# A fused attention and quantised-FFN block: constant rows of the ring written by VectorE in place instead of moved by DMA

**Profiler page.** The page is one execution under the profiler, slowest core; times in us unless marked ns, Lnnn a source line. Parts: engine busy times, 40 slices in busy tenths (PEclk is TensorE's granted clock), DMA queues, the critical chain, the costliest instruction groups (busy, mean ns, idle before and its releaser), DMA issues. The chain is left out here.

```text
span 795.3 us, 16998 instructions
## 1 busy us (share of the span) xinstructions
PE 626.0 (79%) x4808; PEld 336.3 (42%) x4808; DVE 491.4 (62%) x1245; ACT 436.6 (55%) x830; POOL 506.0 (64%) x769
## 2 busy tenths in 40 slices
PE   2276989698887979788788988778897988888962
PEld 1133445354444535444444544444453544444421
DVE  1176767576575758666575766657575766756522
ACT  2013848565564747646474765547475655655750
POOL 8223657848574775849377584947668485946673
PEclk9998989899898999989797988989799999999995
DMA  7213030312203031211303121130313122120000
GB/s 161 62 37 97 21 96 16 99 29 53 63 21 109 16 99 28 76 52 21 96 15 99 28 75 54 29 90 16 101 26 99 30 50 61 21 84 15 18 26 14
DMA packets 82387, 43.81 MB, mean 55 GB/s; under 512 B 29136, under 2 KB 82192, under 8 KB 82192
## 3 DMA queue, kind: packets, MB, share of 16 engines
q1 hardware_dynamic: 81216, 42.34, 19.6%
q10 hardware_dynamic: 1072, 0.27, 0.2%
HBM read 8.66 MB, written 4.19 MB: 16 GB/s over the span
## 5 line engine op out<-in xcount | busy, mean ns | idle before, releaser
L606 DVE TENSOR_REDUCE neg_max<-max_ps 128x1 f32<-128x352 f32 (+15 forms) x768 | 378.8, 527 | 239.5 <-PE max_ps L415 233.9
L526 ACT ACTIVATE probs<-score_ps 128x512 f32<-128x512 f32 x640 | 344.0, 599 | 224.4 <-PE score_ps L368 168.7
L794 POOL TENSOR_SCALAR_AFFINE_SELECT probs<-probs 128x512 f32<-128x512 f32 x256 | 275.4, 1092 | 200.3 <-ACT probs L526 200.2
L415 PE MATMUL max_ps<-k_max,q_rows 104*128 104x32 bf16 (+15 forms) x1024 | 249.7, 315 | 66.7 <-DMA q_rows<-q 50.9
L390 PE MATMUL pv_ps<-probs,v_ones 128*32 128x512 f32 (+3 forms) x2048 | 194.1, 476 | 56.6 <-POOL probs L794 42.1
L415 PEld LDWEIGHTS max_ps<-k_max,q_rows 104*128 104x128 bf16 x1024 | 126.8, 150 | 202.2 <-issue 102.5
L390 PEld LDWEIGHTS pv_ps<-probs,v_ones 128*32 128x32 f32 x2048 | 48.3, 112 | 125.0 <-POOL probs L794 56.6
L368 PE MATMUL score_ps<-q_rows,k_rows 107*128 107x512 bf16 x256 | 90.3, 396 | 0.3 <-ACT probs L526 0.3
L371 PE MATMUL score_ps<-q_rows,k_rows 107*128 107x384 bf16 x256 | 82.3, 341 | 0.5 <-ACT probs L526 0.5
L372 PE MATMUL score_ps<-q_rows,k_rows 107*128 107x128 bf16 x256 | 57.2, 224 | 0.0
L375 PE MATMUL score_ps<-q_rows,k_rows 107*128 107x256 bf16 x256 | 42.2, 289 | 9.2 <-issue 9.1
(11 more groups left out here) (88 smaller groups left out, 550.8 us busy)
## 6 DMA issues: line engine op xcount, KB each, us to landing
q_rows<-q SPq DMA_DIRECT2D x144, 128.0 KB
xa<-in_L_attn_x_dram SPq DMA_DIRECT2D x16, 256.0 KB, 4.1
xr<-in_L_attn_x_dram SPq DMA_DIRECT2D x16, 256.0 KB, 2.8
out_dram<-o_sb SPq DMA_DIRECT2D x16, 256.0 KB, 4.2
k_max<-kf SPq DMA_DIRECT2D x16, 144.0 KB
k_max<-kf SPq DMA_DIRECT2D x16, 108.0 KB
q_rows<-one_hot SPq DMA_DIRECT2D x3, 512.0 KB, 6.7
q_rows<-m_parts SPq DMA_DIRECT2D x96, 8.0 KB, 2.3
```

What stands on the lines that cost most here:

```text
L415: s = pe.matmul(max_ps[:, k % 3, n * width:n * width + width], half[:, i:8 * T:NTILE], k_max[ring][0:K_MAX, n64, PAIR * second:PAIR * seco ...
L526: act.activation(probs[kind][:, 512 * n:512 * n + 512], score_ps[:, (ring + chunk) % 3], ACT.Exp, scale=SCALE).then_inc(exp_done, 1)
L606: dve.tensor_reduce(neg_max[:, p, tiles[0]:tiles[0] + n], src, AX_X, ALU.max, negate=True).then_inc(max_done, 1)
L794: pool.affine_select(out=v, in_=v, compare_op=ALU.is_ge, fill=0.0, base=0, pattern=[[0, 4], [1, TQ], [TQ, 8]], channel_multiplier=-1).then ...
```

**Timings so far.**

- median of 3 runs: 800.64 us
- profiled execution, its time: 797.09 us
- its span: 795.3 us
- TensorE matmul busy: 626.0 us (79%)
- VectorE busy: 491.4 us (62%)
- ScalarE busy: 436.6 us (55%)
- Pool busy: 506.0 us (64%)
- granted TensorE clock, mean: 0.911

**Task.**

```python
# x: (16, 512, 128); 16 heads of 8; one key and one value head
x = x + attn(layernorm(x))
x = x + ffn(layernorm(x))
# attn
latent = x @ Wc_down                    # 128 -> 64
q = (latent @ Wq_up).reshape(B, T, 16, 8)
kv = latent @ Wkv_up;  k, v = kv[..., :8], kv[..., 8:]
att = softmax(where(causal, q . k / sqrt(8), -inf))
y = (att @ v).reshape(B, T, 128) @ Wc_proj
# ffn
scale = maximum(act_scale, 1e-5)
x_int = clip(round(x / scale), -127, 127)
out = (x_int * scale) @ (ternary_weight - 1).T + bias
```

**Modification.** VectorE writes the constant rows into the three buffers of the ring, set 0 at place (0, 3) of turn 0 and sets 1 and 2 at (7, 0) and (7, 1). Pool makes a 32 by 32 triangle in two copies. The six DMA transfers and the tiles they read are gone. SyncE and TensorE wait for the rows of the buffer that they are about to use.

```diff
-        one_hot = sb("one_hot", [PAIR, T], BF16)
-        above = sb("above", [PAIR, NPAIR, PITCH], BF16)
+        tri = sb("tri", [128, PAIR], BF16)
...
-                if isinstance(it, int) and it == 0:
-                    sp.wait_ge(pool_set, HOT_SET)
-                    for n in range(RING):
-                        sp.dma_start(q_rows[n][R_MASK:R_MASK + PAIR],
-                                     one_hot[:, :].rearrange("p (h t) -> p h t", h=1).broadcast_to([PAIR, H, T])).then_inc(hot_moved, 16)
-                    sp.wait_ge(pool_set, ABOVE_SET)
-                    for n in range(RING):
-                        sp.dma_start(k_max[n][R_MASK:R_MASK + PAIR], above[:, :, :]).then_inc(hot_moved, 16)
-                    sp.wait_ge(pool_set, POOL_SET)
-                    sp.wait_ge(hot_moved, 16 * N_HOT)
...
+                if isinstance(it, int) and 0 <= it < RING:
+                    sp.wait_ge(rows_set, (it + 1) * N_SET)
...
-                        pe.wait_ge(hot_moved, 16 * N_HOT)
                         pe.wait_ge(pool_set, POOL_SET)
+                    if slot == 0 and isinstance(it, int) and 0 <= it < RING:
+                        pe.wait_ge(rows_set, (it + 1) * N_SET)
...
+            def set_up_rows(n):
+                count = n * N_SET
+                hot = q_rows[n]
+                by_key = k_max[n][:, :, :].rearrange("p n c -> p (n c)")
+                step = PITCH + 2 * PAIR
+                for lo, hi in ((64, 96), (96, R_M)):
+                    tokens_32 = ident_b[lo:hi, R_MASK:R_M].rearrange("p (g b a) -> p a g b", g=1, a=TQ)
+                    dve.tensor_copy(hot[lo:hi, 0, :].rearrange("p (a g b) -> p a g b", a=TQ, b=PAIR // TQ),
+                                    tokens_32.broadcast_to([hi - lo, TQ, T // PAIR, PAIR // TQ])).then_inc(rows_set, 1)
+                    dve.memset(k_max[n][lo:hi, :, :], 0.0).then_inc(rows_set, 1)
+                    count += 2
+                    dve.wait_ge(rows_set, count)
+                    dve.tensor_copy(hot[lo:hi, 1:H, :], hot[lo:hi, 0:1, :].broadcast_to([hi - lo, H - 1, T])).then_inc(rows_set, 1)
+                    mask = tri[lo:hi, :].rearrange("p (n c) -> p n c", n=1)
+                    dve.tensor_copy(k_max[n][lo:hi, :, 0:PAIR], mask.broadcast_to([hi - lo, NPAIR, PAIR])).then_inc(rows_set, 1)
+                    dve.tensor_copy(by_key[lo:hi, 2 * PAIR:2 * PAIR + (NPAIR - 1) * step].rearrange(
+                        "p (n c) -> p n c", c=step)[:, :, 0:PAIR], mask.broadcast_to([hi - lo, NPAIR - 1, PAIR])).then_inc(rows_set, 1)
+                    dve.tensor_copy(k_max[n][lo:hi, NPAIR - 1, PITCH - PAIR:PITCH], tri[lo:hi, :]).then_inc(rows_set, 1)
+                    count += 4
+                dve.memset(k_rows[n][64:96, :], 0.0).then_inc(rows_set, 1)
+                dve.memset(k_rows[n][96:128, :], 1.0).then_inc(rows_set, 1)
+                count += 2
+                dve.wait_ge(rows_set, count)
+                dve.memset(k_rows[n][96:R_M, :], 0.0).then_inc(rows_set, 1)
...
+                    if isinstance(it, int) and it == FIRST_TURN and at == (0, 3):
+                        dve.wait_ge(pool_set, POOL_SET)
+                        set_up_rows(0)
+                    if isinstance(it, int) and it == 0 and at in ((7, 0), (7, 1)):
+                        set_up_rows(1 + at[1])
                     if isinstance(it, int) and it == FIRST_TURN and at == (8, 0):
                         dve.wait_ge(w_loaded, 16 * N_WEIGHTS)
                         dve.tensor_scalar(scale_sb[:, 1:2], scale_sb[:, 0:1], EPS, None, ALU.max).then_inc(dve_set, 1)
...
-            done(pool.memset(one_hot[:, :], 0.0))
-            keep(one_hot[:, :].rearrange("p (a g b) -> p a g b", a=TQ, b=PAIR // TQ), ALU.not_equal, 1.0, 0,
-                 [[1, TQ], [0, T // PAIR], [TQ, PAIR // TQ]], -1)
-            done(pool.memset(above[:, :, :], 0.0))
-            keep(above[:, :, 0:PAIR], ALU.is_ge, NEG, 0, [[0, NPAIR], [-1, PAIR]], 1)
-            for n in range(NPAIR):
-                at = 2 * PAIR * (n + 1)
-                keep(above[:, n, at:at + PAIR], ALU.is_ge, NEG, 0, [[-1, PAIR]], 1)
-            def set_up_rows():
-                for n in range(RING):
-                    done(pool.memset(k_rows[n][64:96, :], 0.0))
-                    done(pool.memset(k_rows[n][96:128, :], 0.0))
-                    keep(k_rows[n][96:128, :], ALU.is_ge, 1.0, R_M - 96 - 1, [[0, T]], -1)
+            for lo in (64, 96):
+                done(pool.memset(tri[lo:lo + 32, :], 0.0))
+                keep(tri[lo:lo + 32, :], ALU.is_ge, NEG, lo - R_MASK, [[-1, PAIR]], 1)
...
                         pool.wait_ge(ln1_step, 4)
-                        set_up_rows()
                         pool.wait_ge(w_loaded, 16 * N_WEIGHTS)
                         pool.wait_ge(dve_set, 3 * RING + 4)
```

More of the change, by code:

```diff
@@ L192, in program @@
         part_moved = sem("part_moved")
-        hot_moved = sem("hot_moved")
+        rows_set = sem("rows_set")
         x_loaded = sem("x_loaded")
@@ L233, in program @@
         PART_SET = 8
[L234 to L237, removed]
+        POOL_SET = PART_SET + 4
+        N_SET = 15
         N_SPLIT = 2 * PARTS - 1
@@ L584, in _ @@
             dve.wait_ge(dve_set, 3 * RING)
+            def set_up_rows(n):
[22 more added lines that the diff above has]
+                dve.memset(k_rows[n][96:R_M, :], 0.0).then_inc(rows_set, 1)
+                assert count + 1 == (n + 1) * N_SET
             def stats(src, st, tiles, signal):
@@ L730, in _ @@
             assert count[0] == PART_SET
-            done(pool.memset(one_hot[:, :], 0.0))
-            keep(one_hot[:, :].rearrange("p (a g b) -> p a g b", a=TQ, b=PAIR // TQ), ALU.not_equal, 1.0, 0,
-                 [[1, TQ], [0, T // PAIR], [TQ, PAIR // TQ]], -1)
-            assert count[0] == HOT_SET
-            done(pool.memset(above[:, :, :], 0.0))
-            keep(above[:, :, 0:PAIR], ALU.is_ge, NEG, 0, [[0, NPAIR], [-1, PAIR]], 1)
-            for n in range(NPAIR):
-                at = 2 * PAIR * (n + 1)
-                keep(above[:, n, at:at + PAIR], ALU.is_ge, NEG, 0, [[-1, PAIR]], 1)
-            assert count[0] == ABOVE_SET
-            def set_up_rows():
-                for n in range(RING):
-                    done(pool.memset(k_rows[n][64:96, :], 0.0))
-                    done(pool.memset(k_rows[n][96:128, :], 0.0))
-                    keep(k_rows[n][96:128, :], ALU.is_ge, 1.0, R_M - 96 - 1, [[0, T]], -1)
-                assert count[0] == POOL_SET
+            for lo in (64, 96):
+                done(pool.memset(tri[lo:lo + 32, :], 0.0))
+                keep(tri[lo:lo + 32, :], ALU.is_ge, NEG, lo - R_MASK, [[-1, PAIR]], 1)
+            assert count[0] == POOL_SET
             def small_ln(mv, ln, step, b, per, aggr):
```

**Predicted.** It took a serial chain filling the pipeline up to the first maxima product as the bound, TensorE after. Row writes delay k2 and that product by 35 us: 800.6 + 35 is 835 us, range 817 to 856.

**Effect.** The kernel now needs 4.8% more time.

| | before | after |
|---|---|---|
| median | 800.38 us (4 runs) | 838.82 us (4 runs, 837.3 to 842.47) |
| ratio to before | | 1.0484, 95% interval 1.044 to 1.0527 |
| profiled execution: span | 795.3 us | 837.2 us |
| VectorE / Pool busy | 491.4 / 506.0 us | 536.4 / 492.9 us |
| granted TensorE clock, mean | 0.911 | 0.899 |

A forecast was written before the change was run, and what follows sets the result against it.

The forecast's parts named there:

- The fill of the pipeline bounds this part, and a shift of the first maxima product shifts the end: Pipeline fill: a serial chain runs up to the first maxima product at 42.77 us; after that TensorE carries the time.
- Sets 1 and 2 stand ahead of the four instructions on the scale and the ternary weights, and Pool's k2 waits for those: VectorE and Pool, fill: sets 1 and 2 take 34 us, so k2 starts near 61.4 instead of 26.49, 35 us later.
- The early normalisation is real but lost behind set 0: First normalisation: can start 5.4 us before 15.26 us without Pool's one-hot and mask work, but VectorE's set 0 uses that up.
- The transfers of constants are worth nothing: Removed DMA transfers: they end long before anything needs them, so removing them gains nothing.
- One set takes 17 us: VectorE row writes: memset about 4.6 us, copy about 2.1, small copies about 1, twice, plus 1.6 for key rows.
- k_r starts at 22.5 us, held by VectorE's own order: Fill, VectorE: k_r would be ready at 16.2 us but starts behind set 0, at 22.5 instead of 21.63.
- With memsets twice as fast: Case on VectorE's rates: a set takes 12.5 us and the kernel 822 us.

**Why the prediction was right in its outcome, and where it missed.**

The main cause of the measured outcome: about 48 us of row writes on VectorE stand in the chain that fills the pipeline, and the first maxima product came at 80.23 us instead of 42.77. That is 37.5 of the 38.4 us between the medians (800.38 and 838.82). Set 0 made k_r 4.4 us later, sets 1 and 2 held Pool's first key split k2 for another 31.8 us, and from k2 to the first product it took 1.1 us more than before. The rest of set 0's 15.9 us runs in time in which the kernel before still waited for Pool's one-hot and mask work, and doesn't show.

- *The fill of the pipeline bounds this part, and a shift of the first maxima product shifts the end.* Right. The first maximum of VectorE came at 43.1 us before, 80.6 after, 62.4 with sets 1 and 2 behind the scale instructions, 67.7 with faster copies, 57.7 with the sets there and TensorE's wait of turn 0 dropped as well, and 39.8 with only Pool's order changed in the kernel before; time less that start is 757.3, 758.2, 760.2, 758.5, 758.8 and 755.5 us. It is 761.0 in the one run with Pool's wait moved to turn 1 (825.78 - 64.8), and 761.9 with TensorE's wait of turn 0 dropped alone (836.89 - 75.0), the widest from the others. Part of this spread goes with the clock: in the profiled runs, span less first maximum was 752.2 us at 0.912 and at 0.911, 756.6 at 0.899 and 757.7 at 0.891. With Pool's wait moved it was 759.3 at 0.898 and with TensorE's wait dropped 760.4 at 0.891; why these two lie 2 to 3 us higher is open.
- *Sets 1 and 2 stand ahead of the four instructions on the scale and the ternary weights, and Pool's k2 waits for those.* Right, and the largest term. k2 began at 62.84 us, predicted 61.4. With nothing but the order of sets and scale instructions exchanged the kernel took 822.56 us (16.3 less than with the change as it was made); with nothing but Pool's wait moved to turn 1 one run took 825.78 us. This link is some 16 us of the 38.
- *The early normalisation is real but lost behind set 0.* Right in effect, though it was lost in another place (the step that failed, below). `xn` began at 9.05 us instead of 15.26, even earlier than the 9.81 that was reckoned. With only Pool's one-hot and mask work moved behind the first normalisation in the kernel before, and no row writes on VectorE, k_r came 6.2 us earlier and the kernel took 795.27 us, a ratio of 0.9939 (0.9915 to 0.9963).
- *The transfers of constants are worth nothing.* No run removed them alone, so this stays argued; with them kept and Pool's order changed the kernel was the fastest of all.
- *One set takes 17 us.* It took 15.9 us, near by luck: two wrong rates nearly cancel. The zero memset of 4352 bf16 elements ran as 2176 words and took 1.87 us, or 2.3 with the 0.40 us of idle ahead of it, and not 4.6; the copy of 7680 elements took 4.14 us and not 2.1. With memsets twice as fast and nothing else the prediction had 822 us, and the slower copies brought that back. A copy of 14 rows, 7168 elements, took 2.02 us, which is the rate that was predicted; with each copy split into 14 rows and one the kernel took 826.21 us, 12.6 less. Oddness by itself is not what halves the rate: seven blocks of 32 elements took 209 ns and eight 207.
- **The step that failed:** *k_r starts at 22.5 us, held by VectorE's own order.* It started at 26.02. The diff has TensorE wait for set 0 at the start of turn 0, ahead of transposes that read nothing of the ring. They began at 21.45 us, though `xn` was ready at 10.7, so transposes, product and k1 came behind set 0 and not beside it. With that wait dropped the transposes began at 10.84 and k_r at 21.20 us. The prediction followed VectorE's order only and had no term for TensorE's wait. The timing alone hardly shows this link (836.89 us against 838.82, intervals overlapping); with sets 1 and 2 already behind the scale instructions it does, 816.52 us against 822.56. The miss of 3.5 us was nearly covered by sets 1 and 2, 31.8 us where 34 were reckoned. The stretch from k2 to the first maxima product took 17.4 us where it had taken 16.3, which the prediction put at no change.

Total: 835 us predicted, 838.82 measured.

Two rules of the Trainium skill bear on the rates; both are on the page "VectorE: DVE Perf Modes". Its section "Zero memsets can be issued as uint32 (trn2)" says that a memset of zero over 2-byte elements can be issued over half as many words. The trace agrees: `32x2176 uint32` in 1.87 us for 4352 elements, while the memset of ones stayed `32x512 bf16` in 0.48 us against 0.27 us for the zero rows. Its section "What auto-detection actually checks" gives a 16-bit copy with steps of one and within SBUF the fastest mode if the outermost counts of both sides are both even or equal. By the program's shapes the slow copy had 15 rows on both sides, so by that rule it was to be fast; it took 4.14 us, and the measurement decides. The copy of seven blocks on both sides agrees with the rule: 209 ns, against 207 for eight. How the two sides were laid out in the issued instruction no run here shows.

What stays open: with sets 1 and 2 behind the scale instructions and without TensorE's wait of turn 0 the kernel is still 16 us slower than before (816.52 against 800.09). The trace puts that on VectorE, whose sets end at 57.5 us while TensorE has had its operands since 42.69. A kernel that spreads the sets over later turns wasn't tried.

**What to carry to other kernels.**

Before work is moved to another engine in the fill of a pipeline, write down what stands behind it in that engine's own order and who waits for those instructions: here four scale instructions of 0.7 us in all, whose result Pool needs only turns later, carried 32 us of row writes into the chain. Put each new wait directly ahead of the first instruction that reads the data, not at the head of the turn. A copy's row count is worth a look: 14 rows and 1 row took 2.3 us where 15 rows took 4.14.

**What the runs showed of the hardware that was not expected.**

- One copy of 15 repeated rows of 512 bf16 elements took 4.14 us, 14 rows 2.02 us and one row 0.28 us, on 32 partitions as on 8. Seven blocks of 32 elements, an odd count too, took 209 ns and eight blocks 207.
- Each memset of `k_max` was preceded by 0.40 us of idle time put down to issue, six times in the changed kernel, 2.4 us in all. From the end of the copy before it to the start of the next one passed 2.3 us, 1.06 ns a word, where its own row alone gives 0.86 (1872 ns for 2176 words). So the cost of a memset is read here from the rows around it.
- VectorE's row writes beside Pool's splits cost Pool little: with sets 1 and 2 behind the scale instructions k2 took 0.75 us, against 0.68 in the kernel before, and kf 1.15 us in both.
